# Attention and FFN on one core: first load of x in two parts, one more task ahead of the first unit, stores of row 1 behind the first loads

### Which function is being tuned?

```python
xn = layernorm(x)                                   # x: 2 x 1024 x 128, f32
Q, K = rope(heads(xn @ wq.T)), rope(heads(xn @ wk.T))   # 16 heads of 8 channels
V = heads(xn @ wv.T)
scores = where(causal, Q @ K.T / sqrt(8), -inf)
attn = softmax(scores) @ V
ffn = (xn @ CB.T) * (SCB / 127) + bias
out = x + merge(attn) @ wo.T + ffn
```

### What was edited?

The first load of x (four tiles) becomes two loads of two tiles with a semaphore each, and VectorE waits for each pair. `FIRST_TASKS` goes from 3 to 4, the turn of row 3 comes after unit 1 instead of 2, and the other tasks come one unit or so later. The store of the first part of Q's row 1 goes behind the loads of the first stack. The number of transposes that TensorE runs first, whose results nobody reads, goes from 26 to 22. Of quad 0's units, 21 instead of 20 run ahead of the main loop, and all tables of places are new.

```diff
 UNIT_BANK = [
-    [AHEAD (20 times), 38, 38],
-    [5, 7, 8, 9, 9, 10, 12, 14, 16, 17, 19, 21, 22, 24, 26, 28, 29, 30, 31, 32, 33, 35],
+    [AHEAD (21 times), 38],
+    [4, 5, 7, 8, 9, 9, 12, 14, 15, 16, 18, 19, 21, 23, 25, 27, 28, 29, 30, 31, 32, 35],
...
 TURN_BANK = [
-    [AHEAD, 43], [31, 40], [27, 38], [28, 38], [23, 36], [12, 38], [29, 39], [25, 39],
+    [AHEAD, 42], [15, 40], [26, 35], [28, 37], [21, 40], [14, 37], [23, 37], [23, 39],
...
-SPLIT_BANK = [[-3, 4], [-20, -3], [-27, -4], [-18, -18], [-18, -18], [-19, -19], [-21, -21], [-18, -4]]
-LATE_SPLIT = [[-2, -1, 32], [-2, 18, 32], [-2, 23, 37], [20, 44, 59]]
-LATE_BANK = [[1, 8], [8, 30], [28, 31], [34, 52]]
+SPLIT_BANK = [[-3, 2], [-25, -5], [-17, -6], [-8, -8], [-25, -25], [-21, -21], [-12, -12], [-31, -6]]
+LATE_SPLIT = [[-2, 10, 27], [-2, 19, 28], [-2, 29, 50], [19, 59, 59]]
+LATE_BANK = [[6, 30], [9, 30], [32, 54], [55, 62]]
...
-PROJECT_BANK = [261, 271, 292]
+PROJECT_BANK = [261, 271, 290]
...
-FIRST_TASKS = 3
-
-TURN_AFTER = 2
+FIRST_TASKS = 4
+
+TURN_AFTER = 1
 ROWS3_FIRST = 4
-TASK_AFTER = {(3, 0): 0, (3, 1): 1, (4, 0): 3, (4, 1): 4, (5, 0): 5, (5, 1): 7, (6, 0): 9, (7, 0): 11, (7, 1): 13, (8, 0): 15, (8, 1): 17}
+TASK_AFTER = {(4, 0): 4, (4, 1): 5, (5, 0): 6, (5, 1): 8, (6, 0): 9, (7, 0): 12, (7, 1): 14, (8, 0): 16, (8, 1): 18}
...
+        x_first = [sem(f"x_first{m}") for m in range(2)]
...
-            for g in range(4):
+            for first in (0, 2):
+                sp.dma_start(x_sb[:, first:first + 2, :], xv[:, first:first + 2, :]).then_inc(x_first[first // 2], 16)
+            for g in range(1, 4):
...
             store_parts(0)
-            store_part(2, 0)
             sp.wait_ge(pads0_ready, 2)
             load_stack(0, 0)
-            for n, c in ((1, 2), (0, 3), (2, 2), (1, 3), (2, 3)):
+            for n, c in ((0, 2), (1, 2), (0, 3), (2, 2), (1, 3), (2, 3)):
                 store_part(c, n)
...
             def statistics(g):
-                dve.wait_ge(x_in[g], 16)
+                if g > 0:
+                    dve.wait_ge(x_in[g], 16)
                 for t in range(4 * g, 4 * g + 4):
+                    if g == 0 and t % 2 == 0:
+                        dve.wait_ge(x_first[t // 2], 16)
                     last = dve.bn_stats(stats[:, t, :], x_sb[:, t, :])
...
-            for n in range(26):
+            for n in range(22):
                 pe.transpose(bank_a(3)[:, 0:P], ident[:, :], ident[:, :])
```

More of the change, by code:

```diff
@@ L71 @@
 UNIT_BANK = [
-    [AHEAD, AHEAD, AHEAD, AHEAD, AHEAD, AHEAD, AHEAD, AHEAD, AHEAD, AHEAD, AHEAD, AHEAD, AHEAD, AHEAD, AHEAD, AHEAD, AHEAD, AHEAD, AHEAD, AHEAD, 38, 38],
[7 rows of a table removed]
+    [AHEAD, AHEAD, AHEAD, AHEAD, AHEAD, AHEAD, AHEAD, AHEAD, AHEAD, AHEAD, AHEAD, AHEAD, AHEAD, AHEAD, AHEAD, AHEAD, AHEAD, AHEAD, AHEAD, AHEAD, AHEAD, 38],
[7 rows of a table added]
 ]
 TURN_BANK = [
[L82 to L89, removed]
+    [AHEAD, 42],
+    [15, 40],
+    [26, 35],
+    [28, 37],
+    [21, 40],
+    [14, 37],
+    [23, 37],
+    [23, 39],
 ]
 VALUE_BANK = [
[8 rows of a table removed]
[8 rows of a table added]
 ]
 SAVE_BANK = [
[L102 to L109, removed]
-]
-SPLIT_BANK = [[-3, 4], [-20, -3], [-27, -4], [-18, -18], [-18, -18], [-19, -19], [-21, -21], [-18, -4]]
-LATE_SPLIT = [[-2, -1, 32], [-2, 18, 32], [-2, 23, 37], [20, 44, 59]]
-LATE_BANK = [[1, 8], [8, 30], [28, 31], [34, 52]]
+    [24, 50],
+    [22, 44],
+    [18, 45],
+    [18, 45],
+    [19, 47],
+    [20, 49],
+    [24, 44],
+    [18, 45],
+]
+SPLIT_BANK = [[-3, 2], [-25, -5], [-17, -6], [-8, -8], [-25, -25], [-21, -21], [-12, -12], [-31, -6]]
+LATE_SPLIT = [[-2, 10, 27], [-2, 19, 28], [-2, 29, 50], [19, 59, 59]]
+LATE_BANK = [[6, 30], [9, 30], [32, 54], [55, 62]]
 def place(i, bank):
```

### What does the profiler show before the change?

One profiled execution on the slowest core, in us unless ns is written; L12 is line 12 of the kernel. 1 busy time (PEld: TensorE's weight loads), 2 busy tenths in 40 slices (PEclk: granted clock), 3 DMA queues, 4 the chain that ended last, 5 costly groups with the idle time before them and its releaser, 6 DMA issues.

```text
span 250.1 us, 10083 instructions
## 1 busy us (share of the span) xinstructions
PE 234.9 (94%) x4282; PEld 121.2 (48%) x4282; DVE 216.4 (87%) x590; ACT 185.7 (74%) x368; POOL 105.3 (42%) x169
## 2 busy tenths in 40 slices
PE   6887698989999999999999999999999999999963
PEld 6555263244345445544555355445555554454432
DVE  6998568999999999989999999799989999895172
ACT  2177621388988897788887798889888788899931
POOL 5488709764468583270561043005300530170120
PEclk9999999999999999999999999999999999999999
DMA  6835677000014830360045006200740120010603
GB/s 180 250 125 176 207 195 195 11 4 7 3 56 140 257 129 4 112 172 4 4 142 140 4 3 206 78 3 29 234 107 4 50 84 3 5 46 33 181 5 86
DMA packets 15878, 22.96 MB, mean 92 GB/s; under 512 B 1988, under 2 KB 10564, under 8 KB 15832
## 3 DMA queue, kind: packets, MB, share of 16 engines
q1 hardware_dynamic: 15764, 22.29, 29.5%
q10 hardware_dynamic: 68, 0.02, 0.0%
HBM read 13.70 MB, written 8.39 MB: 88 GB/s over the span
## 4 chain that ended last, share of the span: by engine, by line
PE 71%; DVE 16%; DMA 4%; ACT 3%; issue 3%; POOL 1%; SPq 1%; POOLq 0%
PE psA L970 23%; PE psB L970 21%; PE psV L1042 20%; DVE prod L852 11%; DMA ks<-k_scratch 2%; PE psB L953 2%; DMA rest<-o_scratch 2%; PE psA L925 1%; PE psA L1084 1%; DVE rest L865 1%; PE psB L958 1%; ACT ring L733 1%; DMA o_scratch<-ot 1%; POOL rstd L492 1%; DVE prod L814 1%
## 5 line engine op out<-in xcount | busy, mean ns | idle before, releaser
L852 DVE CUSTOM_DVE_ANT_0 prod<-psA,cmask 128x128 f32<-128x128 f32 (+7 forms) x256 | 178.3, 754 | 15.2 <-PE psA L970 13.7
L733 ACT ACTIVATE ring<-psB 128x512 f32<-128x512 f32 x288 | 153.6, 610 | 25.7 <-PE psB L970 22.2
L970 PE MATMUL psB<-qs,ks 128*32 128x512 bf16 (+3 forms) x1536 | 99.0, 327 | 0.1
L970 PE MATMUL psA<-ks,qs 128*32 128x512 bf16 (+3 forms) x1536 | 92.0, 327 | 4.3 <-DMA ks<-k_scratch 2.3
L1042 PE MATMUL psV<-ring,va 128*32 128x512 f32 (+3 forms) x768 | 76.4, 487 | 0.3 <-POOL ring L577 0.3
L970 PEld LDWEIGHTS psB<-qs,ks 128*32 128x32 bf16 x1536 | 40.4, 96 | 49.3 <-ACT ring L733 25.0
L577 POOL TENSOR_SCALAR_AFFINE_SELECT ring<-ring 128x512 f32<-128x512 f32 x64 | 39.4, 636 | 44.4 <-ACT ring L733 44.2
L970 PEld LDWEIGHTS psA<-ks,qs 128*32 128x32 bf16 x1536 | 33.9, 96 | 39.5 <-DVE mx L852 20.0
L557 POOL CAST shifts<-mx 128x16 bf16<-128x16 f32 x16 | 3.1, 196 | 68.1 <-DVE mx L852 68.1
L1042 PEld LDWEIGHTS psV<-ring,va 128*32 128x32 f32 x768 | 22.5, 109 | 16.6 <-issue 7.8
L852 DVE DVE_READ_ACCUMULATOR2_ANT mx<- 128x1 f32 x256 | 21.2, 83 | 0.0
(11 more groups left out here) (95 smaller groups left out, 155.0 us busy)
## 6 DMA issues: line engine op xcount, KB each, us to landing
qs<-q_scratch SPq DMA_DIRECT2D x16, 288.0 KB
ks<-k_scratch SPq DMA_DIRECT2D x16, 288.0 KB
o_scratch<-ot SPq DMA_DIRECT2D x12, 256.0 KB, 2.2
q_scratch<-ot SPq DMA_DIRECT2D x20, 128.0 KB, 2.1
k_scratch<-ot SPq DMA_DIRECT2D x12, 128.0 KB, 2.1
x_sb<-x SPq DMA_DIRECT2D x4, 256.0 KB, 4.2
rope_sb<-rope SPq DMA_DIRECT2D x2, 512.0 KB, 6.5
rot<-o_scratch SPq DMA_DIRECT2D x3, 256.0 KB, 3.4
```

The costliest lines, as they stand in the source:

```text
L733: act.activation(ring[:, s % P_RING, k * HALF:(k + 1) * HALF], bank_b(e % B_RING), ACT.Exp)\
L852: last = dve.tensor_tensor_reduce(masked_scores[:, u % 2, at:at + w], psA[:, (u % 2) * SEQ + at:(u % 2) * SEQ + at + w], cmask[:, SEQ - w: ...
L970: mm = pe.matmul(psum[strip:strip + STRIP, at:at + size], keys[:, strip:strip + STRIP], queries, start=True, stop=True)
```

### How fast was the old version?

| | before |
|---|---|
| measured time | 251.27 us |
| profiled execution | 251.85 us, its span 250.1 us |
| TensorE (PE) matmul busy | 234.9 us, 94% |
| VectorE (DVE) busy | 216.4 us, 87% |
| ScalarE (ACT) busy | 185.7 us, 74% |
| GpSimd (POOL) busy | 105.3 us, 42% |
| chain that ended last | PE 71%, DVE 16%, DMA 4%, ACT 3%, issue 3% |

### What did the forecast say?

TensorE, full from about 80 us, was taken as the bound, so only an earlier start pays. First unit 0.4 plus units 1.2 and a little of the head, less 0.3, is near 1.5 us: 249.7 us, between 248.5 and 251.2.

### Did it help?

Run time went down by 1.1%.

The changed kernel takes 249.42 us (median of 20 executions) against 253.03 us for the kernel before beside it: a ratio of 0.9893, with an interval of 0.9869 to 0.9916. The forecast was 249.7 us.

A forecast was written before the change was run, and what follows sets the result against it.

The forecast's parts named there:

- The work in the full stretch is the same, so the change can only pay ahead of it: From about 80 us TensorE is busy 29.95 of 30 us with unchanged work; gain only by starting that stretch earlier.
- The first unit comes 0.4 us earlier: Ahead of the first unit: keys could land about 1.3 us earlier, but the fourth task awaits ScalarE's save, so 0.4 us.
- The fuller units give 1.2 us, less 0.3 for the turn of row 3: VectorE's idle 0.79 and 0.91 us ahead of units four and five mostly goes, 1.2 us; the earlier turn costs 0.3.
- one more unit changes the order of work, not its sum: Ahead of the main loop: one more unit there only reorders work, so no gain or loss was counted for it.
- Two first loads bring the head 0.3 to 0.4 us forward: In the head, the first pair's statistics run while the second load lands, hiding about half of 0.87 us: 0.3 to 0.4 us.
- The other side: In the full stretch, new tables let TensorE wait for ScalarE and eat the gain: 251.8 us; strongest opposing case.

### Why the total was right, and why its terms were not

At equal clock the kernel became about 2.4 us faster (249.90 against 252.27 us on one chip, medians of 2 and 3), and the cause is threefold, most of it in two parts. The new tables make the loop shorter, here the stretch from quad 1's first maximum to the 266th of the 288 exponentials: it takes 172.27 to 172.32 us in the four traces with the new tables and 173.15 to 173.17 us in the four with the old ones, whatever the lead. Moving row 1's first two stores behind the loads of the first stack, alone, brought the first unit 0.6 us nearer to the save ahead of it in a trace and made the kernel before faster by 1.0 us in a few executions at equal clock (251.28 against 252.27 us, medians of 5 and 3). The new order of tasks gives some 0.4 us.

The forecast of 249.7 us met the measured 249.42 us in part by luck. Between a trace of before and one of after, both at full clock, the first unit came 1.04 us later (forecast 0.4 us earlier), the stretch behind it became 2.22 us shorter (forecast 0.9), and the loop 0.83 us shorter (forecast nothing). Two wrong terms nearly cancelled, and the one left out made the gain 2.0 us instead of 1.5. That the total still fits is due to the time it was taken from: 251.27 us, where the kernel before took 251.85 and 252.27 us at full clock in later runs and 253.03 us beside the result. The ratio of 0.9893 is a gain of 1.07%, to which (over 1%) the forecast gave a chance of 0.15; its interval takes in 1%.

**"The work in the full stretch is the same, so the change can only pay ahead of it": wrong.** The work is the same, but its time is not. Between quad 1's first maximum and the 266th exponential TensorE was busy for 172.60 of 173.15 us before and for 171.65 of 172.32 us after, both at full clock: the busy time itself fell by 0.95 us for the same products (3446 and 3454 matmuls on record). The sums over the windows of that stretch, first the kernel before, then the kernel after (length, then busy time by engine):

```profile
sum 173.15, PE 172.60 PEld 86.98 DVE 163.43 ACT 148.08 POOL 67.17; mean PE 24.66 PEld 12.43 DVE 23.35 ACT 21.15 POOL 9.60
```

```profile
sum 172.32, PE 171.65 PEld 88.47 DVE 163.45 ACT 150.06 POOL 68.71; mean PE 24.52 PEld 12.64 DVE 23.35 ACT 21.44 POOL 9.82
```

The prediction had read 29.95 busy us of 30 as a bound. The Trainium skill (Perfetto Trace Analysis, Identifying the Most-Contended Engine) says that TensorE's busy share is not a good measure of how close a kernel is to its limit, because pipelined instructions look smaller in the trace. This case's trace agrees that the share is no bound: at 99.7% of the stretch, the busy time still fell by 0.95 us.

The same windows for one kind of product at a time (the first busy time is TensorE's) show what gave way. The scores for the maxima (`psA`), the scores for the exponentials (`psB`) and the products with the values (`psV`), before and then after:

```profile
52.86:226.01 173.15, 81.21 (x1360) 31.44 (x1360) 155.75 (x225) 0.00 (x0) 1.00 0.25 73
52.86:226.01 173.15, 91.75 (x1406) 37.80 (x1399) 0.00 (x0) 140.14 (x276) 1.00 0.25 73
52.86:226.01 173.15, 68.02 (x680) 20.00 (x680) 0.00 (x0) 8.69 (x14) 1.00 0.25 73
```

```profile
51.68:224.00 172.32, 82.25 (x1360) 31.63 (x1360) 155.74 (x225) 0.00 (x0) 1.00 0.24 73
51.68:224.00 172.32, 92.24 (x1414) 39.27 (x1415) 0.00 (x0) 140.93 (x276) 1.00 0.24 73
51.68:224.00 172.32, 68.16 (x680) 19.71 (x680) 0.00 (x0) 8.52 (x14) 1.00 0.24 73
```

No kind became shorter: together they take 240.98 us before and 242.65 us after. But time in which two kinds run at once counts once in TensorE's busy time, and that shared time rose from 68.4 to 71.0 us. So the new places let different products run beside each other for longer.

One thing that changed with it is how long weight loads stand idle until ScalarE has freed a bank of `psB`. The waits of the kernel before, between 52.86 and 226 us (for whom, total us, times, longest):

```profile
PEld psB L970 <- ACT ring L733: 20.7, 72, 0.4
```

and of the kernel after, between 51.68 and 224 us, both at full clock:

```profile
PEld psB L975 <- ACT ring L735: 17.0, 57, 0.5
```

There are 15 such waits fewer, 3.7 us in all, nearly all of it hidden behind matmuls: TensorE itself stood idle for 0.55 us before and 0.67 us after. That these waits are the cause of the longer overlap is not shown. Which entry of the tables did it was not tried: quad 1 to quad 2 became 0.25 us longer and the fifth such stretch 0.88 us shorter (24.97 to 24.09 us).

**"The first unit comes 0.4 us earlier": wrong in sign.** The reason was right: the fourth task must wait for ScalarE's save. But the task was given too little time behind that wait: from the save's end at 25.35 us to a unit 0.4 us earlier than 26.46 us there is room for 0.7 us. In the trace of after at full clock it begins 0.14 us after the save ends and holds TensorE for two products of 1.10 and 1.02 us, so the first unit begins at 27.05 us, not at 26.0; with the old order of tasks and the same transfers it begins at 25.32 us. The term was the gain by the transfers without the price of the task, some 1.7 us.

**"The fuller units give 1.2 us, less 0.3 for the turn of row 3": right in kind, too small.** From the first unit to quad 1's first maximum it was 26.85 us before and 24.63 us after: 2.2 us. The forecast counted the two waits of VectorE of 0.79 and 0.91 us, and both are gone. It did not count two things. The fourth task's two products no longer stand in this stretch, since they have moved ahead of it. And with 20 units ahead of the main loop and the old tables the same order of tasks took 25.38 us, with 21 and the new tables 24.63: there VectorE's wait of 0.66 us ahead of the 21st unit is gone. So the step "one more unit changes the order of work, not its sum" failed as well, by 0.75 us with this order of tasks; with the old order the stretch took 26.85 us either way. Against the late first unit, 2.2 less 1.7 leaves about half a microsecond of the new order.

**"Two first loads bring the head 0.3 to 0.4 us forward": not shown in the end.** The first statistics begin at 3.03 and 3.09 us instead of 3.63 and 3.95, but the second load of x, now issued behind two loads instead of one, makes the second statistics wait 0.81 and 0.45 us, and they begin at 5.43 and 5.07 us against 5.35 and 5.03 before (at 4.95 and 4.87 us in two variants with the two loads). Most of the gain is given back one step later. The two loads were not run by themselves.

**The other side, tables that make TensorE wait in the full stretch and 251.8 us: did not happen.** In that stretch the weight loads' waits for ScalarE became fewer.

**The clock.** Part of the spread that both kernels show is TensorE's clock. With 0.00 us of work between 25 and 26 us in the run with the new tables alone, the granted clock went to 0.50 between 27 and 28 us, the lower of its two levels, 1.2 GHz instead of 2.4; in the first trace after it was 0.64 on average from 32 to 36 us, and a task of 1.16 us took 2.08. Other executions with the same idle of 2.3 us ahead of the first unit kept the full clock. The Trainium skill (TensorE: Matmul & The Clock Gate, What's actually happening) says that a gate lowers the clock by how busy TensorE has lately been, in step with its own count and not with the kernel's start; these traces agree in that the same idle had a lower clock behind it in some executions and not in others. The lower clock cost the kernel before 1.3 us (251.85 to 253.10 us) and the changed one 2.3 us (249.28 to 251.53 us). Executions of the kernel before had it more often, 27 of 47 in later runs against 5 of 20 here, which would add to the ratio of the medians; but another six of the changed kernel had it four times, so whether this is a property of the change stays open.

### What carries over to other kernels?

A matmul engine that the profile shows as full for a hundred microseconds may still be shortened by the order of its work: compare the length of the stretch between two fixed events, not the busy share, and check that the event is the same instruction in both. A transfer on the way to the first useful work should be issued ahead of all that nobody waits for yet; here two stores moved behind it gave 0.6 us in a trace and 1.0 us in a few times at equal clock. And when work is pulled ahead of a wait, charge the whole of it to what stands behind, from the moment at which it can begin: two products in front of the first unit cost 1.7 us and had to be earned back.

### What did the runs show that was not expected?

The lead differs by some tenths of a microsecond from one execution to the next with the landing of the first loads (the first unit of the kernel before at 26.01 and 26.46 us), yet behind it the schedule repeats: at full clock 26.85 us from the first unit to quad 1 in four traces, and 173.15 to 173.17 us for the loop. So a gain of 0.8 us in the loop is visible in two single traces, where the times alone spread over 2 us.
